# Moving one input load to another queue and resizing three runs of unread TensorE products in a two-layer attention kernel

### What is the reference?

```python
def _layernorm(x, axis=-1, eps=1e-05):
    ...
def _L0_xattn_ref(x, cond, q_w, q_b, kv_w, kv_b, proj_w, proj_b):
    ...
    q = (x @ q_w + q_b).reshape(B, N, H, hd).transpose(0, 2, 1, 3)
    kv = (cond @ kv_w + kv_b).reshape(B, condN, 2, H, hd)
    ...
    attn = jnp.einsum('bhnd,bhmd->bhnm', q * scale, k)
    attn = jax.nn.softmax(attn, axis=-1)
    out = jnp.einsum('bhnm,bhmd->bhnd', attn, v)
    ...
x = x + _L0_xattn_ref(_layernorm(x, axis=-1), ctx_768, ...)
x = x + _L0_ffn_ref(_layernorm(x, axis=-1), ...)
x = x + _L1_xattn_ref(_layernorm(x, axis=-1), ctx_768, mask_BxS_bk0, ...)
x = x + _L1_ffn_ref(_layernorm(x, axis=-1), ...)
```

### Which lines change?

Sequence 0's context is loaded from ScalarE's queue, as its first transfer, and no longer from SyncE's, where it stood second. Of the calls of `keep_busy`, the first goes from 38 products to 64, the one behind the first keys from 22 to 4, and the one ahead of the first scores (8) is dropped.

```diff
             pe.wait_ge(sem("ident_ready"), 2)
-            keep_busy(38)
+            keep_busy(64)
             pe.wait_ge(sem("ctx_ones"), B)
             pe.wait_ge(sem("loaded_k0"), 32)
             pe.wait_ge(sem("loaded_ctx0"), 16)
             features("k00", w_kv0, ctxT[0], (CK + 1, CK))
-            keep_busy(22)
+            keep_busy(4)
             pe.wait_ge(sem("P_y0"), T)
             transpose32("PX0", y[0])
             pe.wait_ge(sem("loaded_q0"), 16)
@@
             pe.wait_ge(sem("loaded_v0"), 16)
             tokens("v00", ctxT[0], w_kv0, (CK + 1, CK), C)
-            keep_busy(8)
             attend(0, 0)
@@ the list of SyncE
             load("x0", xr[0][:, :, :], x[0].rearrange("(t p) c -> p t c", p=P))
-            load("ctx0", ctxT[0][0:CK, :, :], ctx_t[0].rearrange("(c k) n -> k c n", k=CK))
             load("x1", xr[1][:, :, :], x[1].rearrange("(t p) c -> p t c", p=P))
@@ the list of ScalarE
+            load("ctx0", ctxT[0][0:CK, :, :], ctx_t[0].rearrange("(c k) n -> k c n", k=CK))
             load("k0", w_kv0[0:CK, :, 0:C], kv_w[:, 0:C].rearrange("(c p) n -> p c n", p=CK))
             load("k0", w_kv0[CK:CK + 1, 0, :], kv_b.unsqueeze(0))
             load("q0", w_q0[:, :, :], q_w.rearrange("(c p) n -> p c n", p=P))
```

### What did one profiled run look like?

One profiled execution on the slowest core, in us unless ns is written; L12 is line 12 of the kernel. 1 busy time (PEld: TensorE's weight loads), 2 busy tenths in 40 slices (PEclk: granted clock), 3 DMA queues, 4 the chain that ended last, 5 costly groups with the idle time before them and its releaser, 6 DMA issues.

```text
span 175.9 us, 3408 instructions; the slowest of 8 cores (170.7 to 175.9 us)
## 1 busy us (share of the span) xinstructions
PE 141.8 (81%) x1236; PEld 96.8 (55%) x1236; DVE 127.2 (72%) x272; ACT 80.0 (45%) x154; POOL 61.3 (35%) x86
## 2 busy tenths in 40 slices
PE   5598999793589679989898899998998697875512
PEld 5487877472234346576766568787675553342300
DVE  2262858999898781792798987667869589767493
ACT  2012438313958876932354233325202278778300
POOL 8230072959899979315050030403010000001010
PEclk9999999999569999999999999999999999999995
DMA  4783479048000012020000000006002200000011
GB/s 89 193 241 91 106 197 242 10 118 261 0 4 3 5 37 58 24 69 0 0 0 0 0 4 2 0 0 89 4 0 46 51 2 4 4 2 4 2 60 60
DMA packets 14195, 9.14 MB, mean 52 GB/s; under 512 B 3745, under 2 KB 13729, under 8 KB 14178
## 3 DMA queue, kind: packets, MB, share of 16 engines
q1 hardware_dynamic: 11168, 6.76, 15.8%
q10 hardware_dynamic: 3010, 2.17, 5.0%
HBM read 5.18 MB, written 0.52 MB: 32 GB/s over the span
## 4 chain that ended last, share of the span: by engine, by line
PE 34%; issue 19%; DVE 15%; ACT 12%; DMA 9%; POOL 6%; SPq 3%; DVEq 0%; POOLq 0%; ACTq 0%
PE banks L282 7%; ACT probs L804 7%; PE banks L248 5%; DMA q_stack<-m_T 5%; DVE negmax L1190 5%; PE banks L477 5%; PE banks L267 4%; DMA ctxT<-in_ctx 4%; PE banks L343 2%; PE banks L304 2%; PE banks L324 2%; PE banks L276 2%; POOL wf L993 2%; POOL w_quantized L1021 2%; SPq L650 2%
## 5 line engine op out<-in xcount | busy, mean ns | idle before, releaser
L1190 DVE TENSOR_REDUCE negmax<-banks 128x2 f32<-128x512 f32 x64 | 40.5, 684 | 8.8 <-PE banks L304 8.8
L804 ACT ACTIVATE probs<-banks 128x512 f32<-128x512 f32 x64 | 34.1, 603 | 11.9 <-PE banks L324 11.9
L477 PE MATMUL banks<-ident 128*128 128x128 f16 x336 | 25.0, 236 | 2.1 <-POOL ident L1050 2.0
L477 PEld LDWEIGHTS banks<-ident 128*128 128x128 f16 x336 | 22.4, 107 | 5.5 <-issue 2.9
L282 PE MATMUL banks<-w_gu,f_qT 128*128 128x352 f32 x64 | 20.1, 462 | 0.7 <-ACT f_qT L712 0.7
L343 PE MATMUL banks<-probs,v_aug 128*32 128x256 f32 x256 | 18.0, 400 | 2.0 <-ACT oT L834 1.0
L304 PE MATMUL banks<-k_stack,q_stack 48*128 48x256 f16 x128 | 12.8, 281 | 8.0 <-ACT probs L804 4.6
L282 PEld LDWEIGHTS banks<-w_gu,f_qT 128*128 128x128 f32 x64 | 11.8, 190 | 6.8 <-ACT f_qT L712 1.2
L324 PE MATMUL banks<-q_stack,k_stack 50*128 50x256 f16 x128 | 12.6, 285 | 3.4 <-DMA q_stack<-m_T 1.9
L1033 POOL TENSOR_TENSOR hq<-h_grid,h_scale 128x704 f32<-128x704 f16 x4 | 5.6, 1409 | 25.6 <-DVE h_grid L84 25.6
L976 POOL TENSOR_TENSOR rstd_L<-var_eps_L,minus_half 128x2 f32<-128x2 f32 x2 | 1.4, 696 | 36.5 <-DVE var_eps_L L1111 36.5
(11 more groups left out here) (131 smaller groups left out, 234.9 us busy)
## 6 DMA issues: line engine op xcount, KB each, us to landing
k_stack<-k_parts SPq DMA_DIRECT2D x24, 64.0 KB, 2.6
q_stack<-q_parts SPq DMA_DIRECT2D x14, 64.0 KB, 3.5
nat_gate<-in_L_ffn_w_down SPq DMA_DIRECT2D x1, 704.0 KB, 4.9
nat_gate<-in_L_ffn_w_gate SPq DMA_DIRECT2D x1, 640.0 KB, 5.8
nat_up<-in_L_ffn_w_up ACTq DMA_DIRECT2D x1, 640.0 KB, 5.9
xr<-in_x SPq DMA_DIRECT2D x2, 256.0 KB, 6.4
out<-y SPq DMA_DIRECT2D x4, 128.0 KB, 1.8
ctxT<-in_ctx SPq DMA_DIRECT2D x2, 192.0 KB, 5.6
```

The source lines that it names most:

```text
L477: nc.tensor.matmul(dst[:, 0:P], ident16[:, :], ident16[:, :], start=True, stop=True)
L804: read(nc.scalar.activation(probs[:, h % 8, :], bank_of(name), ACT.Exp, scale=SCALE), name)
L1190: read(nc.vector.tensor_reduce(negmax[l][b][:, :, j, p], bank_of(name).rearrange("p (t k) -> p t k", t=T), AX_X, ALU.max, negate=True), name)
```

### What were the times without the change?

| what | value |
|---|---|
| time, median of 3 | 177.65 us (175.33 to 178.16) |
| the profiled execution's own time | 177.71 us |
| its span on the slowest core (core 3) | 175.9 us |
| spans of cores 0, 1, 2, 3 | 170.7, 173.2, 171.5, 175.9 us |
| spans of cores 4, 5, 6, 7 | 175.2, 171.4, 174.6, 171.4 us |
| busy on core 3: TensorE, VectorE, ScalarE, GpSimd | 81%, 72%, 45%, 35% |
| unread products on core 3 (all `keep_busy` calls) | 336, 25.0 us |
| share of the chain that ended last: TensorE, VectorE, ScalarE, DMA | 34%, 15%, 12%, 9% |

### What happened to the run time?

The edit cost 5.8% of the run time.

The changed kernel took 187.53 us (median of 4, 186.40 to 187.76) against 177.68 us (median of 4, 175.33 to 178.16): a ratio of 1.058, with a 95% interval of 1.044 to 1.072. It is slower by about 6%. The medians in this document are over all executions; the ratios leave out executions far above the kernel's fastest or with one half of the chip longer at a lower clock, which in this case drops some that show just what the change does.

The account below looks back on a forecast made before the run. TensorE's order of work in the first 24 us was taken to set the pace; on the slow core 1.8 + 2.0 + 0.3, about 4.1 us, with the slowest core ending some 3.5 us earlier, gave 174.3 us, range 172.3 to 177.3.

Parts of the forecast that it names:

- its keys wait for the context and then run at half rate: First keys, slowest core: context waited for until 8.21; with 64 products 3.75 us becomes about 1.95, 1.8 us less.
- 18 of the 22 products could go: Behind the first keys: removing them saves about 2.0 of 2.44 us, as normalized input is ready at 9.99.
- the queue to the stacks: Ahead of the first scores: may keep 0.3 us of the 0.6 us given by removing eight products.
- what the head gains or loses reaches the end almost whole: First 24 us to kernel end: core 0 starts scores 5.3 us earlier and ends 5.2 us earlier.
- the eight products ahead of the first scores are 0.6 us to be saved: Just before the first scores: dropping them gives 0.6 us, 0.3 of it counted for the slow core.
- the context would land half a microsecond sooner on ScalarE's queue: Context load at the start: the other queue may bring it half a microsecond sooner, delaying the query weights behind it.
- The way to no gain that was named: In the head: query weights and keys land late, first query waits past 13 us, slow core keeps most lag, 177 us.
- The sum: Slow core's head: 1.8 + 2.0 + 0.3, about 4.1 us; slowest core ends near 172 to 172.5, kernel 174.3 us.
- The range: Whole kernel time: 172.3 to 177.3 us; chances 0.43 faster by over 2%, 0.53 within 2%, 0.04 slower.

Follow-up runs that it names:

- the first runs: Context move alone, three counts alone, weights' load later, and 60 products ahead of the scores: 178.78, 187.96, 183.53 and 178.11 us, beside 178.77 us for the kernel before.

### Why was the prediction wrong?

The main cause of the measured 187.53 us, against 174.3 us forecast: on two of the eight cores of the profiled execution, the last copy of sequence 0's queries landed 4.4 and 4.9 us after its issue, because a load of 384 KB was issued from another queue at the same moment. TensorE stood idle for 3.0 to 3.3 us ahead of the first scores, and its granted clock fell to half in that wait or 0.3 us behind it and stayed there for 24 and 27 us. A core so hit ended at 183.7 or 185.8 us, five of the other six of the same execution at 171.7 to 173.4 us. What shows it is a run in which 60 unread products filled that wait: the copy was as late (up to 5.6 us), the clock stayed full, and the kernel took 178.11 us against 178.77 us before.

**That the slowest core is short of time because its keys wait for the context and then run at half rate, and that core 0 shows what it could do.** Right in its result. With 64 products in front the keys took 1.95 to 1.97 us on every core, in place of up to 3.75. Two cores still waited 1.57 and 1.85 us for their data behind the 64 products, and had the faster rate all the same; so TensorE was not occupied up to the keys on all of them.

**That 18 of the 22 products could go, for 2.0 us, because the normalized input is ready by then.** This is the step that failed. The input was ready, but the 22 products held back something else. The forecast followed the input of the first transposition, and for the copies that feed the first scores it allowed 0.3 us ("the queue to the stacks"), with no case for a fall of the clock behind them. Measured were 0.0 to 0.9 us of wait on six cores and 3.0 and 3.3 us on two. The copies stand in SyncE's list behind six copies of keys, and that list took as long as before or longer: on core 1, 5.00 us for the six, against 3.85 us on core 0 before. ScalarE's list meanwhile goes at the pace of TensorE, and its next item after the query parts of sequence 1 is the load of 384 KB of second-layer weights. In the kernel before it came 1.2 to 2.2 us after the last copy began to be issued; in the changed one between 0.07 us ahead of that and 0.87 us behind it. Four kernels had 64 and 4 products and this load in its place: the changed one, the same with the context back on SyncE's queue, with 60 products in the wait, and with the eight put back. Their profiles hold 32 cores. On ten the weights' load was issued before, or at most 0.11 us after, the last copy began to be issued, and all ten had it land late, after 4.4 to 6.2 us. On the other 22 the load was 0.28 us or more behind, and the copy landed within 3.6 us. With the load alone moved some 1.6 us back no copy took over 3.9 us; the kernel still took 183.53 us, as TensorE now waited 1.98 us for those weights themselves on the slow core of the profiled execution, with the clock at half behind it. With 22 products put back the load came 0.9 us or more behind, no wait was over 1.2 us, and the kernel took 181.85 us against 179.88 us beside it (with a clock of 0.81 on six cores later on), and on another chip 179.57 against 178.12 us. The load is not all that delays the copy: with those 22 it still took up to 4.3 us on some cores. The Trainium skill, page "DMA: Bandwidth & Descriptors", section "Issuing engines are not separate DMA queues", says that transfers started by ScalarE and SyncE run on the same 16 DMA engines and interleave. The trace agrees: a 64 KB copy on one queue took 4.9 us next to a load on the other, where its neighbour took 2.5 us.

**That what the head gains or loses reaches the end almost whole.** Right where the clock kept full behind the first scores, wrong as a complete account: it was read from cores on which it did. An idle stretch in this place can cost more than its length. Core 1 began its scores 3.3 us after core 0, and ended 14.1 us after it. With the eight products put back, two cores of one execution waited 2.84 and 2.90 us; one had its clock at half until about 47 us and ended at 185.0 us, the other until about 27 us and ended at 176.3 us. The Trainium skill, page "TensorE: Matmul & The Clock Gate", section "HAM oscillation — how this bites in real kernels", describes a wait for data that lets the clock drop, so that the work behind it starts cold. The trace agrees: the granted clock went to 0.50 in the 3.31 us of idle.

**That the eight products ahead of the first scores are 0.6 us to be saved.** They were not what held the clock. With them alone put back the kernel took 188.87 us, and waits of 2.5 to 4.3 us stood behind them on five cores of the profiled execution. The saving itself was not measured alone.

**That the context would land half a microsecond sooner on ScalarE's queue.** Not seen, and without weight. With the move alone the keys began at 7.9 us on the mean of the cores, against 7.0 us before (one profile each), and the kernel took 178.78 against 178.77 us.

**The way to no gain that was named**, late query weights, did not occur: the queries of core 1 followed their transposed input after 0.78 us, as before, and began at 11.56 us. The way that did occur was a later item of the same two queues, some 6 us further on.

**The sum.** For cores that were not hit it was nearly right: the first scores began at 19.0 to 20.9 us on them, against 18.4 to 23.7 us before, and five ended at 171.7 to 173.4 us. The sixth, though not hit, ended at 177.1 us, with its clock at half for some 10 us from 50 us on, so this execution would have missed 174.3 us even without the two hit cores. The range failed because it had no case in which a core gets slower than any was before.

Two things are not settled. With the wait gone, by putting 22 products back, the kernel was still 1.3% slower than before, with all cores of the profiled execution at 175 to 176 us; and why SyncE's six copies took up to 5 us on some cores was not tried.

### What carries over to other kernels?

Before taking out filler or idle time, follow every list that runs at the filler's pace: what it holds back may be another queue's large load, and the copy you wait for next may be the one that it falls upon. Compare the issue time of each small copy on the path with that of each large load on any queue, on all cores, and keep the load behind by more than the spread between cores. Where TensorE has to wait anyway, weigh the stretch by what the clock does behind it, not by its length; if products that nobody reads are used to hold the clock, count how much idle time they leave: here, in the profiled executions, 60 of them left 0.8 us at most and the clock held, eight left 2.5 to 4.3 us and it fell.

### What did the runs show of the hardware?

- The half clock held on although TensorE was fully occupied. On core 1 of the changed kernel it stood at 0.50 from 22 to 48 us with 8.00 of 8 us busy in each window from 24 us on. On the cores that were looked at, the return came within 3 us of the start of a run of float16 identity products: 16 from 46.26 us on core 1, 16 from 45.14 us on core 6, and, in the kernel with eight put back, 16 from 47.19 us on core 0 and eight from 26.05 us on core 6. But such a run is not enough: core 4 of that same execution had the same eight from 26.14 us and stayed at half until 47.2 us, and core 1 of the changed kernel, with eight from 27.56 us, until 48.5 us. What brings the clock back was not tested.
- The granted clock of the record does not show every slow stretch. On core 3 of the kernel before it reads 1.00 from 8.2 to 12 us, while the eight passes of the keys took 3.75 us, against 1.97 us on core 0. There the duration of a known instruction tells more.
- The kernel before has such a core too, only rarely: in two of 19 executions beside the first runs it took 185.4 and 185.5 us, with one core at 183.6 and 183.7 us and a mean clock of 0.867 and 0.868. No profile shows the reason there.
